# Token stages without loops, a division behind an offset, and a first projection on float16 parts

## What was changed

The hardware loop goes: `rounds` writes all tiles out in the three token stages. In the second and third stage `divide` of a tile waits until the offset of the tile before is made. In the first stage the normalised tokens and the q, k and v weights become two float16 parts each; each float32 product becomes three float16 products (high by high, low weight by high token, high weight by low token) summed in PSUM. ScalarE copies the high part of the transposed tokens, VectorE subtracts for the low part (`low_flipped`). The setup splits the weights, and scales the v columns and the rows of the output weights by the columns' norms. A tile's tokens are loaded four neighbours to a partition, and the transposes write every fourth column, so that the tokens stand in order again. The diff, cut to its core:

```diff
+                pe.wait_ge(squared, 4)
+                for c in range(EC):
+                    nc.tensor.matmul(sums_v[:, :], ones[:, :], square_v[:, c, :], start=(c == 0), stop=(c == EC - 1))
+                for f in range(EC):
+                    for c in range(EC):
+                        mm = nc.tensor.matmul(turned_v[:, f:f + 1], square_v[:, c, f * P:(f + 1) * P], ones[:, 0:1],
+                                              start=(c == 0), stop=(c == EC - 1))
+                mm.then_inc(summed, 1)
...
+                act.wait_ge(summed, 3)
+                nc.scalar.activation(norm_v[:, :], sums_v[:, :], ACT.Sqrt)
+                nc.scalar.activation(rows_v[:, :], turned_v[:, :], ACT.Sqrt).then_inc(rooted, 1)
+                for c in range(EC):
+                    act.wait_ge(scaled, c + 1)
+                    nc.scalar.copy(w["qkv"][0][:, c, 0:2 * E], qkv[:, c, 0:2 * E]).then_inc(high, 1)
+                act.wait_ge(scaled, EC + 1)
+                nc.scalar.copy(w["qkv"][0][:, :, 2 * E:], qkv[:, :, 2 * E:]).then_inc(high, 1)
...
+                nc.vector.tensor_tensor(square_v[:, :, :], qkv[:, :, 2 * E:], qkv[:, :, 2 * E:],
                                         ALU.mult).then_inc(squared, 1)
...
-                    then(nc.vector.tensor_tensor(w["qkvT"][:, c, E:2 * E], w["qkvT"][:, c, E:2 * E], by_k_a[:, :],
-                                                 ALU.mult))
+                    nc.vector.tensor_tensor(qkv[:, c, E:2 * E], qkv[:, c, E:2 * E], by_k_a[:, :],
+                                            ALU.mult).then_inc(scaled, 1)
+                dve.wait_ge(rooted, 3)
+                then(nc.vector.tensor_scalar(norm_v[:, :], norm_v[:, :], TINY, None, ALU.max))
+                then(nc.vector.reciprocal(by_v[:, :], norm_v[:, :]))
+                then(nc.vector.tensor_scalar(by_v[:, :], by_v[:, :], UNIT, None, ALU.mult))
+                for c in range(EC):
+                    ins = nc.vector.tensor_tensor(qkv[:, c, 2 * E:], qkv[:, c, 2 * E:], by_v[:, :], ALU.mult)
+                ins.then_inc(scaled, 1)
+                then(nc.vector.tensor_scalar(rows_v[:, :], rows_v[:, :], TINY, 1.0 / UNIT, ALU.max, ALU.mult))
+                dve.wait_ge(loaded, 16 * (3 + SUB))
+                for c in range(EC):
+                    nc.vector.tensor_scalar(w["outT"][:, c, :], w["outT"][:, c, :], rows_v[:, c:c + 1], None, ALU.mult)
+                dve.wait_ge(high, EC)
+                nc.vector.tensor_tensor(w["qkv"][1][:, :, 0:2 * E], qkv[:, :, 0:2 * E], w["qkv"][0][:, :, 0:2 * E],
+                                        ALU.subtract)
+                dve.wait_ge(high, EC + 1)
+                nc.vector.tensor_tensor(w["qkv"][1][:, :, 2 * E:], qkv[:, :, 2 * E:], w["qkv"][0][:, :, 2 * E:],
+                                        ALU.subtract)
...
-def rounds(eng, body, stages):
-
-
-    first, last = 8, TILES - 4
-    for i in range(first):
-        body(i, i // 4, i % 4)
-    with eng.Fori(first // 4, last // 4) as n:
-        for u in range(4):
-            body(4 * n + u, n, u)
-    for i in range(last, TILES + stages - 1):
+def rounds(body, stages):
+
+    for i in range(TILES + stages - 1):
         body(i, i // 4, i % 4)
...
-    W_OF = {"q": w["qkvT"][:, :, 0:E], "k": w["qkvT"][:, :, E:2 * E]}
-    W_V = w["qkvT"][:, :, 2 * E:3 * E]
+    AT = {"q": 0, "k": E, "v": 2 * E}
+
+    TERMS = [(0, 0), (1, 0), (0, 1)]
...
-        flip_q = [sb(f"flip_q{k}", [P, EC, BANK]) for k in range(2)]
+        flip_q = [[sb(f"flip_q{k}_{p}", [P, EC, BANK], F16) for p in range(PARTS)] for k in range(2)]
...
-                    sp.dma_start(x_tile[k][:, :, :], x_in[bass.ds(row, BANK), :].rearrange("(s p) e -> p s e", p=P))\
+                    sp.dma_start(x_tile[k][:, :, :], x_in[bass.ds(row, BANK), :].rearrange("(p s) e -> p s e", s=SUB))\
...
                 def flip(t, r, k):
                     pe.wait_ge(normed_ready, t + 1)
-                    wait(pe, flip_copied, t)
+                    wait(pe, flip_low, t)
+
                     for c in range(EC):
                         for s in range(SUB):
-                            mm = nc.tensor.transpose(flipped[:, c, s * P:(s + 1) * P],
+                            mm = nc.tensor.transpose(flipped[:, c, s:BANK:SUB],
                                                      normed[k % 2][:, s, c * P:(c + 1) * P], const["ident"][:, :])
                     mm.then_inc(flipped_ready, 1)
 
                 def projections(t, r, k):
-                    pe.wait_ge(flip_copied, t + 1)
+                    pe.wait_ge(flip_high, t + 1)
                     for c, (kind, at_c) in enumerate(chunks):
                         wait(pe, low_ready, NC * (t - 1) + c + 1)
-                        for e in range(EC):
-                            mm = nc.tensor.matmul(proj[c][:, :], W_OF[kind][:, e, at_c * P:(at_c + 1) * P],
-                                                  flip_q[k % 2][:, e, :], start=(e == 0), stop=(e == EC - 1))
+                        first = AT[kind] + at_c * P
+                        for wp, xp in TERMS:
+                            if c == 0 and xp == 1:
+                                pe.wait_ge(flip_low, t + 1)
+                            for e in range(EC):
+                                mm = nc.tensor.matmul(proj[c][:, :], w["qkv"][wp][:, e, first:first + P],
+                                                      flip_q[k % 2][xp][:, e, :], start=((wp, xp, e) == (0, 0, 0)),
+                                                      stop=((wp, xp) == TERMS[-1] and e == EC - 1))
                         mm.then_inc(proj_ready, 1)
 
                 def values(t, r, k):
@@ -397,10 +439,13 @@
                         wait(pe, v_copied, V_USES * (t - 1) + use + 1)
                         for m in range(PER):
                             s = use * PER + m
-                            for e in range(EC):
-                                mm = nc.tensor.matmul(proj[NC + use][:, m * E:(m + 1) * E],
-                                                      flip_q[k % 2][:, e, s * P:(s + 1) * P], W_V[:, e, :],
-                                                      start=(e == 0), stop=(e == EC - 1))
+                            for wp, xp in TERMS:
+                                for e in range(EC):
+                                    mm = nc.tensor.matmul(proj[NC + use][:, m * E:(m + 1) * E],
+                                                          flip_q[k % 2][xp][:, e, s * P:(s + 1) * P],
+                                                          w["qkv"][wp][:, e, AT["v"]:AT["v"] + E],
+                                                          start=((wp, xp, e) == (0, 0, 0)),
+                                                          stop=((wp, xp) == TERMS[-1] and e == EC - 1))
                         mm.then_inc(proj_ready, 1)
 
...
+                def low_flipped(t, r, k):
+                    dve.wait_ge(flip_high, t + 1)
+                    nc.vector.tensor_tensor(flip_q[k % 2][1][:, :, :], flipped[:, :, :], flip_q[k % 2][0][:, :, :],
+                                            ALU.subtract).then_inc(flip_low, 1)
...
-                    norm, project = tile_at(i, n, u, NORM), tile_at(i, n, u, PROJECT)
+                    norm, turn = tile_at(i, n, u, NORM), tile_at(i, n, u, FLIP)
+                    project = tile_at(i, n, u, PROJECT)
                     if norm:
                         norm_of(*norm)
                     if project:
                         low(*project)
-
-                rounds(dve, body, 3)
+                    if turn:
+                        low_flipped(*turn)
...
                 def divide(t, r, k):
+
+                    wait(pool, offset_ready["a"], t)
                     pool.wait_ge(wide_loaded[k % 2], 16 * EC * (2 * r + k // 2 + 1))
                     nc.gpsimd.tensor_tensor(att[k][:, :, :], att[k][:, :, :], recip_wide[k][:, :, :], ALU.mult)\
                         .then_inc(att_ready, 1)
```

More of the change, by code:

```diff
@@ L101, in weights_phase @@
         by_q_b, by_k_b = sb("by_q_b", [P, NG, G, D // 2]), sb("by_k_b", [P, KB // 2])
+        qkv = sb("qkv", [P, EC, 3 * E])
+        square_v, norm_v, by_v = sb("square_v", [P, EC, E]), sb("norm_v", [P, E]), sb("by_v", [P, E])
+        rows_v = sb("rows_v", [P, EC])
         lora = ctx.enter_context(nc.psum_tensor("lora", [P, EC, E], F32))
+        sums_v = ctx.enter_context(nc.psum_tensor("sums_v", [P, E], F32))
+        turned_v = ctx.enter_context(nc.psum_tensor("turned_v", [P, EC], F32))
         sums_a = ctx.enter_context(nc.psum_tensor("sums_a", [P, 2 * E], F32))
@@ L106, in weights_phase @@
         qk_a_loaded, qk_b_loaded = sem("qk_a_loaded"), sem("qk_b_loaded")
-        zeroed, built, rowmax, allmax = sem("zeroed"), sem("masks_built"), sem("row_max"), sem("core_max")
+        built, rowmax, allmax = sem("masks_built"), sem("row_max"), sem("core_max")
         step, lora_done = sem("quant_step"), sem("lora_done")
```

(57 more changed lines are left out.)

## What the kernel has to compute

```python
x = x + _L0_attn_a_ref(_layernorm(x, axis=-1), L0_attn_a_W_qkv, L0_attn_a_W_out)   # causal
x = x + _L0_ffn_ref(_layernorm(x, axis=-1), L0_ffn_kernel, L0_ffn_bias, L0_ffn_a, L0_ffn_b)
x = x + _L0_attn_b_ref(_layernorm(x, axis=-1), L0_attn_b_Wq, L0_attn_b_Wk, L0_attn_b_Wv, L0_attn_b_Wo)  # rotated, grouped
x = x + _L0_ffn_ref(_layernorm(x, axis=-1), L0_ffn_kernel, L0_ffn_bias, L0_ffn_a, L0_ffn_b)
```

## The kernel as it stood

| stage | stretch, us | TensorE | VectorE | ScalarE | GpSimd | clock | DMA |
|---|---|---|---|---|---|---|---|
| first | 100 to 140 | 40.00 | 20.56 | 17.01 | 0.00 | 1.00 | 0.56 |
| first | 220 to 260 | 40.00 | 21.58 | 17.80 | 0.00 | 1.00 | 0.54 |
| second | 2200 to 2300 | 87.63 | 98.23 | 57.55 | 67.70 | 1.00 | 0.60 |
| third | 5200 to 5300 | 77.88 | 53.25 | 30.45 | 42.21 | 0.93 | 0.69 |

### One profiled run, no edit

How to read it: one execution, slowest core, us unless ns; L and a number is a source line. 1 busy time by engine, 2 the same in 40 slices (tenths; PEclk the granted TensorE clock), 3 DMA queues, 4 the chain that set the end, 5 groups by cost and what they waited for, 6 DMA issues and landing times. The chain is left out here.

```text
span 5484.0 us, 127257 instructions
## 1 busy us (share of the span) xinstructions
PE 4936.2 (90%) x45644; PEld 1816.2 (33%) x45644; DVE 4764.2 (87%) x9029; ACT 4196.8 (77%) x8039; POOL 1234.6 (23%) x2879
## 2 busy tenths in 40 slices
PE   7997998989888877889699999999999999999677
PEld 4652222222222225666222222222222222222466
DVE  5548999999999957999899999999999999997355
ACT  3445888888888874555399999999999999999332
POOL 0002434344444434666200000000000000000243
PEclk9997999999999998999699999999999999999899
DMA  4552222222222216565111111111011011010565
GB/s 151 188 174 64 67 64 71 60 72 60 71 62 69 64 50 180 171 167 147 51 37 31 34 36 33 32 36 36 28 36 37 28 36 36 30 34 22 145 195 169
DMA packets 376614, 421.82 MB, mean 77 GB/s; under 512 B 113456, under 2 KB 274768, under 8 KB 376048
## 3 DMA queue, kind: packets, MB, share of 16 engines
q1 hardware_dynamic: 376048, 414.38, 25.6%
HBM read 233.73 MB, written 178.26 MB: 75 GB/s over the span
## 5 line engine op out<-in xcount | busy, mean ns | idle before, releaser
L1360 DVE TENSOR_REDUCE b_bank_max<-b_scores 128x2 f32<-128x1024 f32 x2048 | 2338.0, 1215 | 38.0 <-PE b_scores L1202 37.8
L1308 ACT ACTIVATE b_probs<-b_scores_t 128x512 f32<-128x512 f32 x4096 | 2226.7, 597 | 162.7 <-PE b_scores_t L1215 77.9
L1308 ACT ACTIVATE a_probs<-a_scores_t 128x512 f32<-128x512 f32 (+1 forms) x2560 | 1284.0, 555 | 293.6 <-PE a_scores_t L1215 267.3
L1233 PE MATMUL b_out_acc<-b_probs,b_v_ones 128*32 128x256 f32 x16384 | 1308.6, 391 | 45.8 <-issue 24.1
L1354 DVE CUSTOM_DVE_ANT_0 a_added<-a_scores,hide 128x128 bf16<-128x128 f32 (+3 forms) x2048 | 910.1, 486 | 94.9 <-PE a_scores L1202 76.1
L1202 PE MATMUL b_scores<-b_k_ops,b_q_ops 48*128 48x512 f16 x4096 | 792.8, 383 | 43.9 <-DVE b_bank_max L1360 26.1
L1215 PE MATMUL b_scores_t<-b_q_ops,b_k_ops 50*128 50x512 f16 x4096 | 800.8, 387 | 16.7 <-ACT b_probs L1308 13.9
L1233 PE MATMUL a_out_acc<-a_probs,a_v_ones 128*32 128x256 f32 (+1 forms) x10240 | 765.3, 371 | 2.1 <-ACT a_out_tile L1291 2.1
L1151 POOL TENSOR_SCALAR_AFFINE_SELECT a_probs<-a_probs 128x128 f32<-128x128 f32 x2048 | 556.7, 292 | 607.0 <-ACT a_probs L1308 597.4
L1202 PE MATMUL a_scores<-a_k_ops,a_q_ops 48*128 48x512 f16 (+3 forms) x3072 | 521.8, 336 | 127.7 <-DVE a_bank_max L1360 54.9
L1360 DVE TENSOR_REDUCE a_bank_max<-a_scores 128x2 f32<-128x1024 f32 x512 | 624.3, 1219 | 11.2 <-PE a_scores L1202 2.2
(11 more groups left out here) (141 smaller groups left out, 4310.1 us busy)
## 6 DMA issues: line engine op xcount, KB each, us to landing
t_x_tile<-in_x SPq DMA_DIRECT2D x64, 512.0 KB, 4.4
attended_a<-a_out_tile SPq DMA_DIRECT2D x64, 512.0 KB, 3.8
attended_b<-b_out_tile SPq DMA_DIRECT2D x64, 512.0 KB, 2.7
a_q_ops<-q_parts_a SPq DMA_DIRECT2D x384, 64.0 KB, 2.7
a_k_ops<-k_parts_a SPq DMA_DIRECT2D x384, 64.0 KB, 2.8
b_q_ops<-q_parts_b SPq DMA_DIRECT2D x384, 64.0 KB, 2.2
q_parts_a<-t_part SPq DMA_DIRECT2D x128, 128.0 KB, 3.2
k_parts_a<-t_part SPq DMA_DIRECT2D x128, 128.0 KB, 2.2
```

What stands on the lines that cost most here:

```text
L1233: mm = nc.tensor.matmul(out_acc[32 * j:32 * j + 32, to:to + queries], v_ones[g][:, i, j % KH, :], probs[(g * NB + n) % NB_BUF][:, j, at:at ...
L1308: nc.scalar.activation(probs[(g * NB + n) % NB_BUF][:, j, 0:WIDTH[n]], scores_t[(G * NB * g + x) % ST][:, 0:WIDTH[n]], ACT.Exp, scale=unsc ...
L1360: ins = nc.vector.tensor_reduce(dst, bank[:, :, 0:hi - lo], AX.X, ALU.max)
```

## Expected

The prediction took TensorE to set the first stage, VectorE to be fullest in the second, and TensorE to wait for the division in the last. Its terms, -80 + 7 - 48 + 6 = -115 us, gave 5362 us, range 5322 to 5408 us.

## Measured

New time over old: 0.972, so faster.

The kernel takes 5323.95 us, the median of four runs (5321.78 to 5326.38); the kernel before took 5476.87 us beside it. The ratio is 0.972 with a 95% interval of 0.9703 to 0.9737, so about 153 us less. The profiled execution has a span of 5320.1 us, against 5484.0 us before.

What follows compares the result with a forecast made beforehand.

Steps and rivals of the forecast that it cites:

- forecast 80 us less: First token stage: float16 parts replace the float32 products, 2.5 us less a tile by 32 tiles, 80 us less.
- the forecast step, from 11.4 to 8.9 us: First stage: time of one tile, 11.4 us before the change and 8.9 us expected after it.
- the records said to make about 11.5 us: First stage before, TensorE a tile: 16 records of 0.44 us, 16 of 0.227 and 8 transposes of 0.13.
- 8.1 us: First stage after, TensorE's work a tile: 4.7 + 2.4 + 1.0 us for float16 products and transposes.
- the 8.5 us: First stage, VectorE a tile: 5.9 us busy, about 1.3 us for a subtraction, and its wait for ScalarE's root.
- forecast 7 us more: Setup: a reciprocal, products and splits added on VectorE's path, 7 us more.
- forecast 48 us less: Second stage: VectorE, the fullest engine, no longer stands behind GpSimd's division; 1.5 us by 32 tiles, 48 us less.
- forecast's 1.5 us a tile: Second stage: net gain a tile, 2.2 us freed on VectorE less about 0.6 us given back by the division.
- 2.2 us a tile: Second stage: VectorE time freed at offset "a", which takes 2.40 us against 0.16 us for "f".
- the 0.6 us: Second stage: the moved division slows the next VectorE operations and gives about 0.6 us a tile back.
- forecast 6 us more: Last stage: the division TensorE waits for starts later, but VectorE's wait for the token load leaves room; 6 us more.
- Without the loops I expect nothing: Token stages: writing out the hardware loops was expected to change nothing in the time.

## Review

### Why the prediction was right, and where it was not

The change was forecast to save 115 us, to 5362 us, and saved 153: 5323.95 us is 2 us above the lower end of the stated range. The main cause of the measured outcome is two shorter stages: the first by 80.9 us, through float16 products, and the second by 73.6 us, of which the division's place alone brings 67.8 us. The stage times come from profiled executions, whose spans differ by 163.9 us, 11 us more than the medians. The first stage and the setup came out as forecast; the second stage was 26 us and the third 21 us shorter than forecast, so the two misses went the same way.

**First stage: forecast 80 us less, measured 80.9 us less.** TensorE set the pace before and after, busy for 40.00 of 40 us, and its products add up to the time of a tile. From one start to the next, a record of 512 columns takes 0.429 us in float32 and 0.216 us in float16, one of 256 columns 0.216 and 0.109 us, a transpose 0.109 us. Before, 16 × 0.429 + 16 × 0.216 + 8 × 0.109 = 11.2 us, and after, 24 × 0.216 + 24 × 0.109 + 8 × 0.109 = 8.67 us; both are what a tile took (11.20 and 8.67 us). That the forecast step, from 11.4 to 8.9 us, had the right size is in part luck. The 11.4 us came from a count of tiles, and the records said to make about 11.5 us add up to 11.7, as they overlap; TensorE's own work after the change was put at 8.1 us, with 0.196 us for a product, from the attention; and the 8.9 us was set above the 8.5 us that VectorE was to need with its waits. VectorE is busy 7.0 us a tile and sets nothing. A float32 product of 512 columns is two records, 0.86 us, and three float16 ones of 0.216 us stand for it. The Trainium skill, "FP8 and Floating Point Precision", section "TensorE Precision Notes", says that true float32 takes four passes; the ratio of 4 here agrees. That the float16 parts are the cause rests on this sum and on exclusion, since they were not run alone: with the loops written out alone the stage kept its 369 us, and with the old order of the tokens put back it kept its 288 us.

**Setup: forecast 7 us more, measured 6.3 us more.** VectorE's last operation on the weights ends at 38.1 us instead of 31.2 us; the added reciprocal, products and splits stand ahead of it, as forecast.

**Second stage: forecast 48 us less, measured 73.6 us less.** The mechanism was right: VectorE stood behind GpSimd's division. With the division's place alone changed, the stage took 67.8 us less, 2.1 us a tile. Both terms of the forecast's 1.5 us a tile (2.2 less 0.6, which is 1.6) were mis-sized. The offset was to free 2.2 us a tile and freed 1.4: its mean fell from 2404 to 964 ns, as GpSimd's addition still stands ahead of it. And the 0.6 us that the division was to give back by slowing VectorE's next operations did not come: the subtraction behind the offset takes 0.68 us before and after, and the mean of the two subtractions of a tile fell, from 1204 to 967 ns, 0.5 us a tile; with the offset's 1.4 us that is 1.9 of the 2.1 us. The cost went to the division itself, which grew from 2.34 to 2.69 us on GpSimd; that engine had the time, as in the kernel with that one edit it still waited for VectorE's shuffles for 58.1 of 300 us. In the whole change TensorE is busy for 100.00 of 100 us, and its products, each at its usual distance from start to start, fill 295 of the 300 us from 2100 to 2400 us. That ends the gain at 14.8 us a tile, from 17.2 us.

**Third stage: forecast 6 us more, measured 15.0 us less.** This is the step that failed: "Without the loops I expect nothing." With the tiles written out alone this stage took 20.5 us less, 356.7 us instead of 377.2. The round trip of the token load set its pace (VectorE's reciprocal at the head of each round waits for that load), and the issues of the DMA queue are part of that trip: from the reciprocal to the load's issue 4.31 to 4.53 us passed in the 20 rounds of the loop and 3.32 to 3.73 us in the rounds written out. The sentence that VectorE waits for the token load was in the forecast, but it was taken as room for the division and not as a path that could be shortened. The cost of the division's later start was right in size: without the loops it is 362.2 - 356.7 = 5.5 us against the forecast 6, and 7.8 us by the kernel with the old order of the tokens, whose third stage is the same code and took 364.5 us. With the loops in place it is 2.6 us, about as much as those two differ (2.3 us). Where in the stage it falls stays open: in the kernel after a round takes 10.25 us and the end, from the last reciprocal on, 45.0 us, in the one with the old token order 10.46 and 40.9 us, against 10.32 and 37.3 us with the tiles written out alone. That it is no more fits the chain through the division, which is about as long as a round was. The kernel after, one tile of the third stage (start, duration, engine, line, operation):

```profile
5151.13 2.35 POOL L880 TENSOR_TENSOR t_att<-t_att,t_recip_wide 128x1024 f32<-128x1024 f32 x1 [7.08 <-DVE t_offset_a L935]
...
5153.53 3.72 PE L727 MATMUL t_y_att<-w_out_b,t_att 128*128 128x256 f32 x16 [2.00 <-POOL t_att L880]
...
5157.29 1.22 DVE L941 TENSOR_TENSOR t_x<-t_y_att,t_x_tile 128x1024 f32<-128x1024 f32 x1 [3.38 <-PE t_y_att L727]
...
5158.55 1.41 DVE L924 BATCH_NORM_STATS2 t_stats_a<-t_x 128x6 f32<-128x256 f32 x4
5159.87 0.41 DVE L928 BATCH_NORM_AGGREGATE t_moments_a<-t_stats_a 128x2 f32<-128x6 f32 x4
5160.32 0.30 ACT L813 ACTIVATE t_std_a<-t_moments_a,eps 128x4 f32<-128x4 f32 x1 [1.14 <-DVE t_moments_a L928]
5160.72 0.18 DVE L933 RECIPROCAL t_rstd_a<-t_std_a 128x4 f32<-128x4 f32 x1 [0.44 <-ACT t_std_a L813]
5160.94 0.16 DVE L935 SCALAR_TENSOR_TENSOR t_offset_a<-t_moments_a,t_rstd_a 128x4 f32<-128x4 f32 x1
5161.18 2.35 POOL L880 TENSOR_TENSOR t_att<-t_att,t_recip_wide 128x1024 f32<-128x1024 f32 x1 [5.39 <-DVE t_offset_a L935]
```

Division, output product, residual, statistics, offset, and the next division: each starts where the one before ends, 10.05 us from division to division, which is the median of the stage too. That chain is new: before, the division waited for a DMA (156.5 of 320 us), and now it waits for the offset (170.0 of 300 us). It has taken the place of the load's round trip, by which a round took 11.3 us on average in the loop and 10.3 us written out, but the two are close: VectorE's wait for the load is 38.7 of 300 us in the kernel after and still 72.7 of 300 us in the one with the old token order. The output product's wait for the division has hardly changed, 72.2 of 320 us before and 65.7 of 300 us after.

### What to carry to other kernels

A tiny operation with a long duration is a wait in disguise: compare it with the same operation elsewhere in the trace, and look for what ends at the same instant on the neighbouring engine. When a stage's pace is a DMA's round trip, count the issues that stand ahead of the load in its queue as part of the trip; the loop's overhead, which cost nothing on a full engine here, was paid there in full. And where a stage is full on TensorE in float32, three float16 products for one float32 product are a gain of a quarter of its product time (0.65 against 0.86 us here), as long as the engine that makes the low parts has the room.

### What the hardware showed that was not expected

The DMA issues are slower inside the hardware loop. In the third stage the issue of the reciprocals' store took 665 to 672 ns (one 648) in the loop's rounds of the kernel before, 610 to 640 ns in its written rounds, and 580 to 595 ns where all rounds are written out; that of the sums' load has a median of 592 ns before and 552 ns written out. In the loop, register instructions stand between the issues. Why the written rounds beside a loop are slower than those of a kernel without one stays open. On TensorE, busy without a pause, the loop cost nothing that shows: the first stage took 368.7 us with it and 369.1 us without.

Transposes that write every fourth column of PSUM cost as much as those that write neighbouring columns (24.3 us busy for 187 in the kernel after, 22.8 us for 176 before, 0.13 us each), and pieces four times as large in the token load moved its median time to landing only from 4.5 us (the kernel after with the old order put back) to 4.2 us.
